# Three V units moved from the prologue into the first steps, zero matmuls at the start, and new queue and step orders

## The diff under test

V's units 1 to 3 of batch 0 are taken from the prologue and attached to steps 0, 1 and 2; they stage in `stage_hi`, `stage_lo`, in k's rotation buffers and in `stage_f`. TensorE runs 24 matmuls on zeros before the first transposes and 8 behind them. In batch 0, k is scaled in place in PSUM and rotated from there. In SyncE's queue the first load of the gating weights comes ahead of the load of kt, batch 1 of x comes earlier, and the parts of Wk are stored four steps later. The last batch is added and stored in two halves. The lists of work in the prologue and in each step are reordered on all engines; of the steps only TensorE's is shown.

```diff
-    prologue = [("L", 0, 0), ("L", 0, 1)] + [(kind, 0, i) for kind in "KTV" for i in range(NB)]
-    at_step = {}
+    prologue = [("L", 0, 0), ("L", 0, 1)] + [(kind, 0, i) for kind in "KT" for i in range(NB)] + [("V", 0, 0)]
+    at_step = {i - 1: ("V", 0, i) for i in range(1, NB)}
...
+        def stage_pair(s):
+            if s == ("V", 0, 2):
+                return k_a[:].bitcast(F32R), k_b[:].bitcast(F32R)
+            return stage_hi[:], stage_lo[:]
...
             load_x0()
+            load_x(1)
             load_ident()
             load_wq(1)
+            load_mask()
             store_slot(staged[0])
             store_slot(staged[1])
-            load_mask()
+            store_slot(staged[2])
             load_wf(1)
-            load_x(1)
-            store_slot(staged[2])
             store_slot(staged[3])
+            load_wf(0)
             store_slot(staged[4])
             load_kt(1)
-            load_wf(0)
-            store_slot(staged[7])
-            store_slot(staged[5])
-            store_slot(staged[6])
...
             def store_first_wk(t):
-                if t == 2:
+                if t == 6:
                     store_wkv(0)
...
-            store_out(B - 1)
-            sp.wait_ge(y_out, 16 * B)
+            for r in range(2):
+                sp.wait_ge(y_last, r + 1)
+                sp.dma_start(out_rows[B - 1, :, 2 * r:2 * r + 2], y_sb[:, (B - 1) % YR, 2 * r:2 * r + 2]).then_inc(y_out, 16)
+            sp.wait_ge(y_out, 16 * (B + 1))
...
+            def run_in(count):
+                zeros = q_lo[:, 1].rearrange("p h t -> p (h t)")[:, 0:S]
+                for i in range(count):
+                    mm = pe.matmul(bank_y[1][:], zeros[:, 0:P], zeros, start=True, stop=True)
+                mm.then_inc(ran_in, 1)
+
+            pe.wait_ge(zeros_made, 1)
+            run_in(24)
             slot(("L", 0, 0), 0)
             slot(("L", 0, 1), 0)
+            run_in(8)
             slot(("K", 0, 0), 0)
...
             def body(t):
-                scores(t + 1, 1)
-                transposes(t - 1, 3)
-                weighted_values(t - 2)
-                scores(t + 1, 0)
-                transposes(t, 0)
-                scores(t + 1, 3)
-                at_unit(q_transposes, t + 5)
-                transposes(t, 1)
-                scores(t + 1, 2)
-                slot_at(t + 1)
-                out_proj(t - 2)
-                transposes(t, 2)
-                at_unit(q_proj, t + 6)
+                at_unit(q_transposes, t + 6)
+                transposes(t + 1, 1)
+                slot_at(t + 2)
+                out_proj(t - 1)
+                transposes(t + 1, 2)
+                at_unit(q_proj, t + 7)
+                scores(t + 3, 1)
+                scores(t + 3, 0)
+                transposes(t + 1, 3)
+                weighted_values(t)
+                scores(t + 3, 3)
+                transposes(t + 2, 0)
+                scores(t + 3, 2)
...
             def k_rotate(b, c, part):
                 m = NB * b + c
+                k = heads_of(kv0_banks[c]) if b == 0 else k_row[:]
...
-                    rotate(k_a, k_b, k_row[:], ck[:, c], sk[:, c], 0)
...
+                    rotate(k_a, k_b, k, ck[:, c], sk[:, c], 0)
...
+            def add_last(r):
+                if r == 0:
+                    dve.wait_ge(y_half, 1)
+                    dve.wait_ge(ffn_added, 2 * B)
+                else:
+                    dve.wait_ge(wo_done, NH)
+                y = y_sb[:, (B - 1) % YR, 2 * r:2 * r + 2].rearrange("p j c -> p (j c)")
+                dve.tensor_tensor(y, y, bank_y[r][:], ALU.add).then_inc(y_last, 1)
...
             def k_scale(b, c):
                 m = NB * b + c
                 act.wait_ge(k_pow, m + 1)
-                if b == 0 and m > 0:
-                    act.wait_ge(k_rope, m)
-                src = heads_of(kv0_banks[c]) if b == 0 else k_row[:]
+                k = heads_of(kv0_banks[c]) if b == 0 else k_row[:]
                 for h in range(KV):
-                    i = act.activation(k_row[:, h], src[:, h], ACT.Copy, scale=k_rstd[:, h:h + 1])
+                    i = act.activation(k[:, h], k[:, h], ACT.Copy, scale=k_rstd[:, h:h + 1])
                 i.then_inc(k_scaled, 1)
```

More of the change, by code:

```diff
@@ L72, in build @@
     staged = [s for s in slots if s[0] in "TV"]
+    early = [s for s in staged if s in prologue]
     def slots_before(t):
@@ L84, in stores_before @@
     def stores_before(s):
-        return 16 * sum(stage_dmas(o) for o in staged[:staged.index(s)] if o[1] > 0)
+        return 16 * sum(stage_dmas(o) for o in staged[:staged.index(s)] if o not in early)
     NWF = (2 * CC * F + FC * C) // 512
@@ L212, in build @@
         kt0_stage = probs[:, 1, 0:W4]
-        v3_stage = probs[:, 1, W4:2 * W4]
         def psum(name):
@@ L372, in load_v @@
                 if g == 1:
-                    for i in range(4):
-                        sp.wait_ge(stage0_out[i], 16 * stage0_total[i])
-                elif g % KV == 0:
+                    sp.wait_ge(stage0_out[0], 16 * stage0_total[0])
+                if g == 1 or g % KV == 0:
                     sp.wait_ge(stage_out, stores_before(("V", b, NB - 1)) + 16)
@@ L410, in _ @@
             stage0_total = [0] * 4
-            for s in staged[:8]:
+            for s in early:
                 stage0_total[staged.index(s) % 4] += stage_dmas(s)
@@ L454, in load_wv @@
             def load_wv(b):
+                if b == 1:
+                    sp.wait_ge(wkv_out[1], 16 * CC)
                 sp.wait_ge(slot_ready, order["K", b, 3] + 1)
@@ L520, in body @@
             def body(t):
-                store_first_wv(t + 1)
-                load_x_at(t - 7)
-                store_wq_at(t - 4)
[L524 to L536, removed]
+                store_first_wk(t - 1)
+                store_wo(t - 4)
+                load_x_at(t - 6)
+                load_wo(t - 3)
+                load_wq_at(t - 2)
+                load_wk_at(t)
+                store_slot_at(t - 2)
+                store_out_at(t - 4)
+                store_first_wq(t - 1)
+                load_x2(t - 2)
+                store_first_wv(t + 3)
+                load_wv_at(t - 2)
+                load_v_at(t - 1)
+                load_wf_at(t - 2)
+                store_wq_at(t - 4)
+                load_kt_at(t)
             for t in range(FIRST, NSTEP + MORE):
                 body(t)
-            store_out(B - 1)
-            sp.wait_ge(y_out, 16 * B)
+            for r in range(2):
+                sp.wait_ge(y_last, r + 1)
+                sp.dma_start(out_rows[B - 1, :, 2 * r:2 * r + 2], y_sb[:, (B - 1) % YR, 2 * r:2 * r + 2]).then_inc(y_out, 16)
+            sp.wait_ge(y_out, 16 * (B + 1))
         @block.tensor
@@ L616, in q_proj @@
                     pe.wait_ge(slot_lo, lows[half + 1])
+                if u == 2:
+                    pe.wait_ge(ran_in, 2)
                 if u < 2:
@@ L716, in out_proj @@
                     mm = pe.matmul(o, oT_lo[:, r, t], wo_sb[:, w, 0], start=False, stop=end, skip_group_check=True)
+                    if n == NH - 1 and j == 1:
+                        mm.then_inc(y_half, 1)
                 mm.then_inc(wo_done, 1)
@@ L861, in k_rotate @@
                         dve.wait_ge(k_added, m)
-                    rotate(k_a, k_b, k_row[:], ck[:, c], sk[:, c], 0)
-                else:
-                    rotate(k_a, k_b, k_row[:], ck[:, c], sk[:, c], 1)
-                    rotate(k_a, k_b, k_row[:], ck[:, c], sk[:, c], 2).then_inc(k_rope, 1)
+                    if m == NB:
+                        dve.wait_ge(stage_out, stores_before(("T", 1, 0)))
+                    rotate(k_a, k_b, k, ck[:, c], sk[:, c], 0)
+                else:
+                    rotate(k_a, k_b, k, ck[:, c], sk[:, c], 1)
+                    rotate(k_a, k_b, k, ck[:, c], sk[:, c], 2).then_inc(k_rope, 1)
             def masked_min(n, i):
@@ L873, in masked_min @@
                 elif n == 1:
-                    for a in (0, 3):
-                        dve.wait_ge(stage0_out[a], 16 * sum(stage_dmas(s) for s in staged[a:8:4]))
+                    dve.wait_ge(stage0_out[0], 16 * sum(stage_dmas(s) for s in early[::4]))
                 dve.wait_ge(scores_ready[i], n + 1)
@@ L987, in act_second, with make_zeros @@
                     dve.tensor_tensor(act8[:, hc], act_b[:], act_magic[:], ALU.subtract).then_inc(act_done, 1)
+            def make_zeros():
+                dve.memset(q_lo[:, 1].rearrange("p h t -> p (h t)")[:, 0:S].bitcast(F32), 0.0).then_inc(zeros_made, 1)
             def layernorm(t, part):
@@ L1041, in wk_low @@
                     dve.tensor_tensor(wkv[:, 1, c], wk_raw[:, c], wkv[:, 0, c].bitcast(F32), ALU.subtract).then_inc(wk_lo_done, 1)
+            make_zeros()
+            ln_statistics(0)
             dve.memset(neg_half[:], -0.5).then_inc(neg_half_made, 1)
-            ln_statistics(0)
             ln_moments(0)
             ln_variance(0)
-            wk_low()
             centre(0, 0)
```

(149 more changed lines are left out.)

33 lines of the change are left out of this document (14 added, 19 removed).

## The computation

```python
xn = layernorm(x)                         # x: 4 batches x 512 rows x 256, f32
q, k, v = xn @ Wq, xn @ Wk, xn @ Wv       # 32 heads of q, 4 of k and v, 128 wide
q, k = rope(rms_norm(q, q_norm_w)), rope(rms_norm(k, k_norm_w))
attn = softmax(causal(q @ k.T * 128 ** -0.5))
y1 = (attn @ v) @ Wo                      # each k and v serves 8 heads of q
gate, up = e4m3(xn) @ e4m3(Wg[0]), e4m3(xn) @ e4m3(Wg[1])
y2 = e4m3(gelu(gate) * up) @ e4m3(Wl)     # results in bf16
out = x + y1 + y2
```

## Baseline

| | |
|---|---|
| Median of three runs | 1183.92 us (1182.39 to 1184.83) |
| Profiled execution, its time | 1182.57 us |
| Profiled execution, its span | 1180.8 us |
| Busy: TensorE, VectorE, ScalarE, GpSimd | 1137.7, 1014.6, 939.7, 742.9 us |
| TensorE busy, by stretch: 0 to 10, 10 to 20, 20 to 30, 30 to 40, 40 to 50 us | 0.00, 7.48, 8.97, 4.69, 8.99 us |
| TensorE busy, by stretch: 50 to 60, 60 to 70, 70 to 80 us | 7.61, 7.50, 9.00 us |
| TensorE and VectorE busy, 100 to 150 us | 48.47 and 49.52 us |
| TensorE and VectorE busy, 300 to 600 us | 298.18 and 257.85 us |
| TensorE busy, 1160 to 1170 and 1170 to 1181 us | 7.53 and 4.54 us |

### Its profile

One profiled execution on the slowest core, in us unless ns is written; L12 is line 12 of the kernel. 1 busy time (PEld: TensorE's weight loads), 2 busy tenths in 40 slices (PEclk: granted clock), 3 DMA queues, 4 the chain that ended last, 5 costly groups with the idle time before them and its releaser, 6 DMA issues.

```text
span 1180.8 us, 27065 instructions
## 1 busy us (share of the span) xinstructions
PE 1137.7 (96%) x7456; PEld 1015.9 (86%) x7456; DVE 1014.6 (86%) x2814; ACT 939.7 (80%) x3398; POOL 742.9 (63%) x938
## 2 busy tenths in 40 slices
PE   5689999999999999999999999999999999999997
PEld 4578898898888899999888899999988888988886
DVE  5899988878999977787899997888789999899984
ACT  5677888878888878977888887887788887788873
POOL 5788877767776645654666664665566665665641
PEclk9899999999999999999999999999999999999999
DMA  3763534534232142443322142243322212212111
GB/s 114 227 215 104 173 127 140 193 112 144 95 106 93 63 152 68 147 137 108 109 73 99 32 139 81 90 157 104 126 73 79 93 63 99 90 64 72 42 39 36
DMA packets 79361, 126.27 MB, mean 107 GB/s; under 512 B 5840, under 2 KB 49872, under 8 KB 74352
## 3 DMA queue, kind: packets, MB, share of 16 engines
q1 hardware_dynamic: 78176, 122.31, 31.8%
q10 hardware_dynamic: 816, 1.57, 0.4%
q0 software_dynamic: 224, 0.66, 0.2%
HBM read 87.82 MB, written 36.70 MB: 105 GB/s over the span
## 4 chain that ended last, share of the span: by engine, by line
PE 72%; DVE 18%; issue 5%; ACT 2%; DMA 1%; SPq 0%; DVEq 0%; POOL 0%; ACTq 0%
PE bank_t L677 9%; PE bank_q L546 5%; PE bank_o L548 5%; PE bank_o L546 5%; PE bank_o L547 5%; PE bank_q L548 5%; PE bank_q L547 5%; PE bank_s L546 4%; PE bank_s L548 4%; PE bank_s L547 4%; PE bank_y L714 4%; PE bank_y L716 4%; PE bank_y L715 4%; DVE probs L880 3%; PE bank_q L635 3%
## 5 line engine op out<-in xcount | busy, mean ns | idle before, releaser
L1456 POOL TENSOR_SCALAR probs<-probs,inv_sum 128x256 f32<-128x256 f32 (+3 forms) x512 | 288.0, 572 | 225.5 <-DVE inv_sum L889 225.5
L880 DVE CUSTOM_DVE_ANT_0 probs<-bank_s,maskf,q_scale 128x256 f32<-128x256 f32 (+3 forms) x512 | 277.2, 542 | 29.9 <-PE bank_s L659 28.9
L896 DVE TENSOR_TENSOR pT_lo<-bank_t,pT_hi 128x384 fp32r<-128x384 f32 (+2 forms) x512 | 231.1, 452 | 73.4 <-ACT pT_hi L1253 73.2
L1238 ACT ACTIVATE probs<-probs,exp_bias 128x256 f32<-128x256 f32 (+3 forms) x512 | 284.2, 559 | 5.9 <-DVE exp_bias L880 4.1
L1253 ACT ACTIVATE pT_hi<-bank_t 128x384 fp32r<-128x384 f32 (+2 forms) x512 | 208.7, 408 | 57.1 <-PE bank_t L677 57.0
L677 PE MATMUL bank_t<-idf,probs 128*128 128x128 f32 x1280 | 223.8, 273 | 4.2 <-POOL probs L1456 2.5
L1439 POOL TENSOR_TENSOR rope_a<-rope_a,rope_b 128x512 f32<-128x512 f32 x128 | 165.0, 1289 | 51.9 <-DVE rope_b L815 51.6
L1426 POOL TENSOR_TENSOR q_scale<-q_meansq,neg_half 128x4 f32<-128x4 f32 x128 | 131.3, 1026 | 65.2 <-DVE q_meansq L845 64.1
L714 PE MATMUL bank_y<-wo_sb,oT_hi 128*128 128x256 f32 x512 | 158.7, 310 | 4.0 <-DVE oT_lo L903 3.7
L677 PEld LDWEIGHTS bank_t<-idf,probs 128*128 128x128 f32 x1280 | 154.7, 141 | 7.4 <-issue 3.5
L546 PE MATMUL bank_s<-kt_ring,q_hi 128*128 128x256 f32 (+2 forms) x384 | 150.8, 393 | 1.2 <-DVE exp_bias L880 0.7
(11 more groups left out here) (212 smaller groups left out, 2918.8 us busy)
## 6 DMA issues: line engine op xcount, KB each, us to landing
wq_sb<-wq_split SPq DMA_DIRECT2D x24, 1024.0 KB, 5.2
wo_sb<-wo_split SPq DMA_DIRECT2D x96, 256.0 KB, 2.7
wq_split<-wq_sb SPq DMA_DIRECT2D x8, 1024.0 KB, 5.7
wo_split<-wo_sb SPq DMA_DIRECT2D x32, 256.0 KB, 2.2
kt_ring<-kt_split SPq DMA_DIRECT2D x15, 512.0 KB, 3.4
wkv<-wkv_split SPq DMA_DIRECT2D x6, 1024.0 KB, 5.7
v_cur<-v_split SPq DMA_DIRECT2D x15, 384.0 KB, 2.9
wo_raw<-in_wo SPq DMA_DIRECT2D x32, 128.0 KB, 2.4
```

The lines of the kernel that those rows point to most:

```text
L880: dve.tensor_tensor_reduce(probs[:, r, tri(i)], bank_s[i % 2][:, 0:w], maskf[:, S - w:S], scale=q_scale[:, q % 2, i, n % 4:n % 4 + 1], sca ...
L896: dve.tensor_tensor(p_blocks(pT_lo, r, i, w), bank_t[i % 2][:, 0:w * P].rearrange("p (j t) -> p j t", t=P), p_blocks(pT_hi, r, i, w).bitca ...
L1238: act.activation(p, p, ACT.Exp, bias=exp_bias[:, n % 2, i:i + 1], scale=-1.0, accum_out=row_sum[:, n % 2, i:i + 1]).then_inc(exp_done[i], 1)
L1456: pool.tensor_scalar(p, p, inv_sum[:, n % 2, i:i + 1], 1.0, ALU.mult, ALU.mult).then_inc(probs_ready[i], 1)
```

## Measured

The kernel needs nearly the same time, 0.16% more.

The changed kernel took 1184.82 us (median of 20 runs, 1183.9 to 1186.39), the kernel before beside it 1183.4 us: a ratio of 1.0016, 95% interval 1.001 to 1.0022. It is 1.4 us slower, where I had forecast 8 us less.

A forecast was written before the change was run, and what follows sets the result against it. The prediction took TensorE to bound the kernel's middle, with gains only before about 80 us, in a chain of waits through VectorE, GpSimd and transfers, and after the last matmul: 2 + 2 + 3 + 1 = 8 us, giving 1176 us, range 1167 to 1184.

The forecast's parts named there:

- The reordered step can win almost nothing: Middle of the kernel: TensorE is busy 298.2 of 300 us from 300 to 600 us, so reordering gains almost nothing.
- My way to the other side: All 128 steps: the new order costs 0.1 us each, 13 us, giving 1189 us; slower by over 0.2%: chance 0.12.
- The price of the start: Before about 80 us, on the chain through VectorE, GpSimd and transfers: three terms of 2, 2 and 3 us.
- Zeros ahead of the first projections: Start, TensorE: work on zeros brings ten projection matmuls from about 0.43 to 0.23 us each, winning 2 us.
- k read from PSUM in its rotation: Start: k's first rotation product falls from 1.62 us toward q's 0.60 us; about two of four rotations on chain, 2 us.
- Gating weights loaded earlier: Start: VectorE waits for weights queued behind kt; loading them earlier frees up to 5 us, counted as 3 us.
- the three V units in the first steps: First steps: they take nothing away and let the first scores start earlier, inside the same 3 us.
- The end: After the last matmul: last addition and store split in halves, the first ahead of the last matmuls, winning 1 us.

## Looking back

### Why the prediction was wrong

I had forecast 1176 us, 8 us less: 7 us at the start, 1 us at the end, nothing from the reordered steps. Measured were 1184.8 us, 1.4 us more. Below, a lead or a loss at a step is the start of that step's weighted values against the kernel before.

**The main cause is the new order of the steps, and in it one place of VectorE's list.** With the old step lists put back on the four compute engines the changed kernel took 1180.5 us, and the 7.1 us that it loses from step 24 to 127 were gone; the new lists in the old kernel alone cost 7.2 us over the same steps and 11 us in all. In the new lists a small addition (q's mean squares, 128x4), just ahead of q's low part, falls beside GpSimd's 1.17 us product of the gate. It takes 1.02 us there instead of 0.16 us and ends 0.03 us after the product does: GpSimd holds it. q's low part, which VectorE takes out of a PSUM bank, comes late, and TensorE's next projection of q waits for that. 25 of the 32 products do this, and the long additions come to 36.8 us, against 9.4 us before the change. With these two neighbours swapped, and nothing else, the changed kernel took 1168.6 us, 16 us less. The same swap in the kernel before is worth 1.3 us, so the cost belongs to the new lists. The old lists were not free of holds: there 26 of the 32 products hold another operation of VectorE, and VectorE's busy time in all was nearly the same (1014.6 us before, 1015.7 us after). But behind that one stands the low part of the probabilities. What the new order changed is the work that stands behind the held operation.

**"The reordered step can win almost nothing" was the first step that failed.** I took it from TensorE's 298.2 busy of 300 us, and so left the steps out of the sum. That says little of what an order can lose: VectorE was 94% busy in steps 24 to 40, and the order decides which of its operations meets a long GpSimd one. The lists cost 3.7 us beside the rest of the change and 11.3 us without it. As a bound on the gain it came out in size, but not by its own reasoning: with the swap the steps from 24 to 127 are 6.0 us shorter than before, where TensorE had stood idle for 7.8 us, yet only 2.7 us of that are less idle time. The other 3.3 us are less busy time (876.0 against 872.7 us, the same matmuls), so the busy time itself moves with the order. My way to the other side, 0.1 us a step over all 128 steps, named the place; from step 24 on it was the stages with the gate's products alone, 7 us.

**The price of the start was the second: 7 us forecast, 0.7 us measured at step 24 with the old step lists, 3.8 us with the new ones.** Beside the old lists everything else in the change was worth 2.3 us instead of 8, 1.4 us of it at the end. (Beside the new lists it is 9.9 us, since these, put into the old kernel alone, lose 4.4 us before step 24 too.)
- Zeros ahead of the first projections, 2 us: nothing. Without them the kernel took the same 1184.8 us. They bring the projections from 0.43 to 0.23 us each (nine slow ones on the chain, not ten), but the second group, eight at 3.67 us, itself stands before the first projection, which starts at 16.6 instead of 14.5 us.
- k read from PSUM in its rotation, 2 us: the operation is as forecast, 0.67 us against 1.62 us, but I had misread why. From SBUF it takes 0.68 us as well; the 1.62 us were a hold by GpSimd's addition, beside which it began. And k's chain was no shorter: the last transposes of k come at 39.58 us, against 38.36 us. In the trace after the change GpSimd's last addition for k waits 1.00 us for TensorE's transposes of the k unit before, and these stand behind transposes of q, which had waited 3.39 us for ScalarE. That is the prologue's new order on TensorE, which I had not priced; it is read from one trace, and no run put that order back.
- Gating weights loaded earlier, 3 us: the event came, the price did not. VectorE began on them at 49.36 us instead of 52.66 us, without a wait; but the wait for them had been 0.64 us, and the operation ahead of them was itself already 2.6 us earlier (48.69 against 51.26 us).
- With the old step lists the lead was 1.5 us at the first weighted values and 0.7 us at step 24. What became of the rest of those 2.6 us isn't shown; the three V units in the first steps, which I had counted as taking nothing away, were not tested alone.
- In the changed kernel the new lists add 3 us to that lead, though they suffer the hold there too, from GpSimd's work on the low part of Wq (11 long additions): with the swap the lead at step 24 is 7.2 us. That this is the size of my 7 us is chance, it comes by other terms.

**The end, 1 us: right.** From the last weighted values to the end of the span it is 6.9 us instead of 8.3 us, 1.4 us less, in the runs with the halved store whatever their lists.

What stays open is how the 16 us of the swap divide between q's low part coming earlier for TensorE (its recorded waits for it were 7.9 us) and VectorE being held for less time (long additions of 19.3 instead of 36.8 us). The swap does both at once. By the traces 13.1 us of it lie from step 24 to 127, 8.2 us as less idle time of TensorE and 4.9 us as less busy time.

### What to carry to other kernels

When the order of work on an engine changes, look in the stage where the second engine is nearly full for operations whose duration differs between the two traces, and for what stands behind them: the same 128x4 addition at 0.16 and at 1.02 us led here to 16 us, while the waits of TensorE alone named only the operation behind it. Put an operation that can be held behind the one that another engine waits for, and next to a long GpSimd operation place one that reads PSUM. TensorE's busy share near 100% said nothing here of what a new order could lose, and its busy time itself moved with the order; a step list is judged together with those of the other engines. Before a time of an operation is put down to where its operand lies, look for the same operation elsewhere in the trace: the first product of k's rotation took 0.68 us from SBUF where GpSimd did not hold it.

### What the runs showed of the hardware

An operation on 4 numbers a partition can take 1.02 us because GpSimd is at work: all 38 long additions of the changed kernel, and all 15 of the kernel before, end 0.02 to 0.03 us after an operation of GpSimd ends, so they are held and not slowed. An operation of VectorE that reads one operand from PSUM, q's low part, took 0.67 us beside the same product. The first product of k's rotation shows both sides: with its operands in SBUF it took 1.62 us when it began 0.19 us after a GpSimd addition, and with k in PSUM 0.69 us when it began 0.11 us after another such addition. The Trainium skill, "SBUF — State Buffer", section "Who interferes with whom", says that VectorE and GpSimd share one pair of ports, that whichever starts first has it for the whole instruction and the other is blocked, and that an operation of VectorE with at most one operand in SBUF, outside the modes that use both ports, does not contend. The trace agrees with this for the product (0.67 us) and, as far as blocking goes, for the addition (1.02 us). The addition has a single operand in SBUF, so by that section of the Trainium skill it contends only in a mode that uses both ports, which its kind of operation (tensor_scalar) can enter; no run here shows the mode.

The second thing is that such a hold moves with the lists: with VectorE's old list among three new ones only 6 additions were long, but 25 of the 32 products held another operation ahead of q's low part, for 1.13 instead of 0.28 us, and the kernel took 1199.5 us, while all four old lists took 1180.5 us and all four new ones 1184.8 us.
